# A graph layer's own products moved beside the main loop, its gathers re-paced, and its normalization placed behind the loop

## The chip, the cores and the metric

The kernel runs on one core of one Trainium2 chip. The metric is the device time in microseconds of one launch. The core has five engines that run beside each other: TensorE (PE), VectorE (DVE), ScalarE (ACT), GpSimd (POOL) and SyncE (SP). SP only issues transfers; POOL here mainly issues indirect gathers.

## The reference

N = 6250 nodes with 128 numbers each (x), and E = 206250 edges (src, dst), sorted by dst. For each edge the message is a linear map of [x_dst, x_src - x_dst], and each node takes the maximum over its incoming edges:

```python
x_i = x[dst]
x_j = x[src]
feat = jnp.concatenate([x_i, x_j - x_i], axis=-1)
msg = feat @ W.T + b
out = jax.ops.segment_max(msg, dst, num_segments=x.shape[0])
out = jnp.where(jnp.isfinite(out), out, 0.0)
x = _layernorm(x + out, axis=-1)
```

The message splits into a part of the destination alone, A = x (W1 - W2)^T + b, and a part of the source alone, B = x W2^T. So out = A + max over the edges of B[src]. A is called the own product below.

## The kernel before

**Layout.** Node h * 50 + l lies in partition h (0 to 124) at position l (0 to 49). Positions are taken in 13 groups of 4 (GROUPS, the last has 2). Edges of a node are found by counting in the sorted dst, so that each node's up to 64 source keys are fetched by an indirect gather: one gather for each position l, 50 in all (L543), each of which needs its column of `pos_i`.

**Head (0 to about 103 us).** SP loads windows of dst, src and all of x in five chunks. PE and ACT transpose x into `xT`, compute B, and split B in three bf16 parts (`parts`). SP writes B to a table in HBM. DVE (`count_dve`, L991) and ACT (`count_act`) count positions in three pieces of l: 0 to 7, 8 to 23, 24 to 49. POOL gathers the keys of a piece once `s_pos` says that the piece is counted. DVE sorts the keys of piece 0 (`order_keys`, L1059 and L1060), and `place_tiles` turns them into bits.

**Main loop (about 108 to 864 us).** The table is also cut in 50 tiles by the source's position. For each group g and each tile t PE makes a one-hot code (`dot`, L817), ACT takes it to SBUF (L680), and PE multiplies it with the three parts (`pick`, L831). So PE picks, for each node, its one edge into that tile. Two tiles are a pair; there are 25 pairs in a group and 325 in all. DVE takes the running maximum of a pair (`next_max`, L1323), from two PSUM buffers `p_pair`: pair n + 2 can start only when the maximum of pair n is done. PE, ACT and DVE step each other on semaphores. Between tiles 40 and 46 of a group PE also turns the bits of the next group (`turn_bits`, L805).

**Beside the loop on DVE.** `between()` calls `next_max` between two steps of the sorts of pieces 1 and 2, of `make_list` and of `place_tiles`. The code of DVE is one stream, so the order of this work is fixed: prepare(1), place(1), prepare(2), make_list, take_list, place(2). Until place(1) is done only the pairs of groups 0 and 1 exist, so the stream stops at reached = 45 there.

**Gathers.** An edge beyond the first one of a node into the same tile can't be picked. Up to 8 such edges a node are gathered from the table by POOL (`gather_static`, L556), one block of 8 gathers for each position; more of them go through a list over all partitions (14 blocks, folded by L1269), whose result is written to `history` by SP and gathered back (7 blocks `ends`). In order the 71 blocks are: 31 static (positions 0 to 30), 14 list, 5 static (31 to 35), 7 ends (6 of 8 gathers and one of 2), 14 static (36 to 49). Four buffers (`RING`) hold the blocks, so block k is gathered only when block k - 4 is folded. Behind block 25 (`WINDOW_AT = 26`) POOL first waits for `look_i` out of `make_list` and gathers three windows of the list (L577). DVE folds a block into M in `serve()`, which `next_max` calls by a pace:

```python
while served[0] * BLOCK_TIME + 7 < reached[0] and can_serve():
    serve()
```

With `BLOCK_TIME = 4.9` block k is folded when `reached`, the count of pairs taken so far, passes 4.9 k + 7. What is left behind pair 325 is folded in the tail.

**Tail (864 to 959 us).** x is loaded again (its place was used for bits), PE transposes it again (L871) and computes the own products with the bias (L881, L884), DVE adds them, adds x, and takes means and variances (`finish`, L1398 to L1414), ACT takes the root and scales (L721, L706), and SP writes the groups. While blocks are left, DVE alternates between a fold and a group whose positions are complete. A check for unsorted input ends the program; its slow path isn't taken here.

Of the kernel before, what the change touches and what calls it, by code (L numbers as in the profile page):

```python
# [5 lines left out]
P = 128  # L6
F32 = mybir.dt.float32
# [14 lines left out]
def build(nc, x, src, dst, W, b, out):  # L22
# [25 lines left out]
    ACT_LO = list(range(10, LO + 1, 2))  # L48
    KEYS = 64
# [17 lines left out]
    STATIC_1, STATIC_2 = 31, 36  # L67
    WINDOW_AT = 26
# [27 lines left out]
    rest_counts = nc.dram_tensor("rest_counts", [P], F32, kind="Internal").ap()  # L96
    history = nc.dram_tensor("history", [LOWEST_ROW + P, D], F32, kind="Internal").ap()
# [11 lines left out]
    with ExitStack() as ctx:  # L109
# [34 lines left out]
        b_row = carve(big, 29696, [GROUP * D])  # L144
        minus_bf = carve(mid, 57088, [P], BF16)
        xT_end = [carve(big, 32768 + i * 2048, [GROUP * HI]) for i in range(2)]
# [17 lines left out]
        running = [carve(mid, 16384 + i * SLOTS * D * 4, [SLOTS, D]) for i in range(2)]  # L164
        hot = [carve(mid, 26624 + i * 1024, [GROUP * HI], BF16) for i in range(4)]
# [49 lines left out]
        fold_tmp = sb("fold_tmp", [P, D])  # L215
# [67 lines left out]
        s_x_again = sem("s_x_again")  # L283
# [24 lines left out]
        s_pA = sem("s_pA")  # L308
        s_pxT_end = sem("s_pxT_end")
        s_xT_end = sem("s_xT_end")  # L310
# [92 lines left out]

        def turn_tiles(k):
            return k * TURN, min((k + 1) * TURN, LO)

        @block.sync
        def _(sp):
            for h0, h1 in ((1, 113), (113, HI)):
                sp.dma_start(dst_hi[h0:h1, :], windows_of_dst(h0, h1)).then_inc(s_dst_hi, 16)  # L410
            sp.dma_start(dst_pad[0:E].rearrange("(p k) -> p k", k=PER_HI),
                         dst.rearrange("(p k) -> p k", k=PER_HI)).then_inc(s_pad, 16)
            sp.dma_start(w_sb, W).then_inc(s_w, 16)
            sp.wait_ge(s_tails, 3)
            sp.dma_start(bass.AP(tensor=dst_pad.tensor, offset=E, ap=[[PAD, P - 1], [1, PAD]]),
                         tail_dst[0:P - 1, :]).then_inc(s_pad, 16)
            src_main = src[0:(P - 1) * EDGE_COLS].rearrange("(p k) -> p k", k=EDGE_COLS)
            for p0, p1 in ((0, 112), (112, P - 1)):
                sp.dma_start(src_i[p0:p1, :], src_main[p0:p1, :]).then_inc(s_src, 16)
            sp.dma_start(src_i[P - 1:P, 0:E - (P - 1) * EDGE_COLS],  # L420
                         src[(P - 1) * EDGE_COLS:E].rearrange("(a k) -> a k", a=1)).then_inc(s_src, 16)
            for c in range(CHUNKS):
                for h0, h1 in HI_SPLIT:
                    sp.dma_start(x_sb[h0:h1, CHUNK_LO[c]:CHUNK_LO[c + 1], :],
                                 x_rows[h0:h1, CHUNK_LO[c] * D:CHUNK_LO[c + 1] * D]).then_inc(s_x[c], 16)
            sp.wait_ge(s_zeros, 1)
            zero_cols = zeros.bitcast(I32)[:, 0:STRIDE // 16]
            for at, n in ((0, 1), ((HI + 1) * STRIDE, P + LOOKS - HI - 1)):
                sp.dma_start(rests[at:at + n * STRIDE].rearrange("(a k) -> a k", a=16 * n), zero_cols[0:16 * n, :]
                             ).then_inc(s_rest_zero, 16)  # L430
# [15 lines left out]
            for c in range(CHUNKS):  # L446
                sp.wait_ge(s_B, CHUNK_GROUPS[c + 1])
                for h0, h1 in HI_SPLIT:
                    sp.dma_start(table_tiles(h0, h1, CHUNK_LO[c], CHUNK_LO[c + 1]),
                                 M[h0:h1, CHUNK_LO[c]:CHUNK_LO[c + 1], :]).then_inc(s_table[c], 16)  # L450
# [1032 lines left out]
```

## Time and profile before

| | us |
|---|---|
| timed runs | 962.12 and 969.85, median 965.99 |
| the profiled execution's own time | 960.31 |
| its span | 958.6 |
| busy: PE, DVE, POOL, ACT | 724.3, 788.1, 644.0, 535.0 |
| granted TensorE clock, mean | 0.885 |

The time of the profiled execution is 1.7 us more than its span. The profile's columns are: start in us from the span's start and duration in us in a timeline, busy time and mean ns in a list of groups, and in brackets how long the engine had been idle and what released it.

### The profile page before, as it was taken

To read this page: it belongs to the slowest core of one execution; us is meant where nothing else is said; L and a number is where in the kernel's file an instruction comes from. 1 tells how busy PE (TensorE), PEld (TensorE's weight loads), DVE (VectorE), ACT (ScalarE), POOL (GpSimd) and SP (SyncE) were. 2 spreads that over 40 slices of the span, in tenths; PEclk is the share of its full clock that TensorE was granted. 3 is DMA by queue.
4 is the path that set the end of the run, shared out by engine and by line. 5 is a ranking of instruction groups with operands and counts; after the bars stand their busy time and mean duration, and the time that the engine had idled before them with its cause. 6 is when DMAs were issued, how large, how long until landed. Compare 5 with 4: busy or idle time off the path is not lost.

```text
span 958.6 us, 11731 instructions
## 1 busy us (share of the span) xinstructions
PE 724.3 (76%) x3193; PEld 354.2 (37%) x3193; DVE 788.1 (82%) x1425; ACT 535.0 (56%) x892; POOL 644.0 (67%) x648
## 2 busy tenths in 40 slices
PE   3740598946868777777779888887899999978474
PEld 3630234313324333333334343432434444455242
DVE  5669699998999999997997877778676767777676
ACT  2990366633655535444547665666677777762234
POOL 6377777637777777724777777666677777777700
PEclk9775699987999979998999999999999999995555
DMA  8631111101111121101111332223211111452212
GB/s 228 194 91 14 38 50 48 48 18 46 47 47 48 48 47 44 39 20 36 47 48 53 97 97 94 88 90 97 85 50 55 51 50 53 126 114 63 74 49 62
DMA packets 33179, 64.47 MB, mean 67 GB/s; under 512 B 11511, under 2 KB 19378, under 8 KB 32847
## 3 DMA queue, kind: packets, MB, share of 16 engines
q0 software_dynamic: 19824, 38.82, 14.9%
q1 hardware_dynamic: 13287, 24.83, 8.7%
q8 instruction: 31, 0.51, 0.2%
q14 instruction: 37, 0.30, 0.1%
HBM read 49.08 MB, written 15.36 MB: 67 GB/s over the span
## 4 chain that ended last, share of the span: by engine, by line
PE 29%; DVE 24%; issue 7%; POOL 3%; ACT 2%; DMA 0%; DVEq 0%; ACTq 0%; POOLq 0%
PE p_pair L831 19%; DVE mid L1323 8%; PE p_dot L817 5%; DVE mid L1269 4%; POOL mid L556 3%; DVE mid L1250 2%; PE p_turn L805 2%; DVE mid L1127 1%; PE p_pair L884 1%; PE p_pair L881 1%; DVE mid L1129 1%; ACT mid L680 1%; DVE mid L1131 1%; DVE mid L1126 1%; DVE order L1211 0%
## 5 line engine op out<-in xcount | busy, mean ns | idle before, releaser
L831 PE MATMUL p_pair<-mid,parts_sb 126*128 126x500 bf16 (+1 forms) x1950 | 520.8, 378 | 115.9 <-DVE mid L1323 106.5
L680 ACT ACTIVATE mid<-p_dot,code_bias 126x500 bf16<-126x500 f32 (+1 forms) x650 | 428.2, 662 | 303.3 <-PE p_dot L817 302.7
L556 POOL DMA_INDIRECT mid<-table,stage x400 | 419.0, 1048 | 149.5 <-issue 116.4
L1323 DVE TENSOR_TENSOR mid<-mid,p_pair 128x1000 f32<-128x1000 f32 (+1 forms) x312 | 359.7, 1153 | 102.1 <-PE p_pair L831 82.3
L831 PEld LDWEIGHTS p_pair<-mid,parts_sb 126*128 126x128 bf16 x1950 | 157.9, 99 | 380.1 <-ACT mid L680 211.9
L817 PE MATMUL p_dot<-mid,code_w 126*126 126x500 bf16 (+3 forms) x650 | 245.1, 377 | 0.0
L556 POOL DMA_INDIRECT mid<-table,list_key x112 | 107.2, 957 | 42.4 <-issue 32.4
L817 PEld LDWEIGHTS p_dot<-mid,code_w 126*126 126x126 bf16 (+1 forms) x650 | 91.5, 141 | 68.5 <-issue 7.2
L543 POOL DMA_INDIRECT keys_sb<-keys_dram,pos_i x50 | 48.0, 960 | 33.8 <-DVE pos_i L1003 19.0
L1250 DVE TENSOR_TENSOR mid<-mid 125x512 f32<-125x512 f32 x100 | 55.6, 556 | 14.6 <-DMA mid<-table,stage 12.8
L1059 DVE TENSOR_TENSOR order<-order 125x256 int16<-125x256 int16 (+2 forms) x126 | 57.1, 453 | 1.8
L556 POOL DMA_INDIRECT mid<-history,end_idx x50 | 48.0, 960 | 15.2 <-issue 15.2
L1060 DVE TENSOR_TENSOR order<-order 125x256 int16<-125x256 int16 (+2 forms) x126 | 53.9, 428 | 0.0
L805 PE MATMUL p_turn<-ident_bf,big 125*126 125x125 bf16 (+1 forms) x126 | 29.5, 357 | 17.5 <-DVE big L1217 17.5
L1269 DVE SCALAR_TENSOR_TENSOR mid<-mid,cap 128x128 f32<-128x128 f32 x112 | 39.4, 352 | 3.5
L881 PE MATMUL p_pair<-big,one_row 1*125 1x512 f32 (+1 forms) x26 | 25.7, 1090 | 20.2 <-ACT big L712 20.2
L672 ACT CAST mid<-p_turn 126x500 bf16<-126x500 f32 (+3 forms) x39 | 21.5, 552 | 34.3 <-PE p_turn L805 34.3
L805 PEld LDWEIGHTS p_turn<-ident_bf,big 125*126 125x126 bf16 (+1 forms) x126 | 31.4, 319 | 22.3 <-DVE big L1217 17.9
L721 ACT ACTIVATE mid<-mid,eps 125x4 f32<-125x4 f32 (+1 forms) x13 | 3.9, 297 | 56.4 <-DVE mid L1414 56.4
L805 PE MATMUL p_turn<-ident_bf,mid 125*126 125x125 bf16 (+1 forms) x24 | 6.0, 386 | 33.9 <-DVE mid L1217 32.6
L884 PEld LDWEIGHTS p_pair<-big 128*125 128x125 f32 x100 | 22.2, 325 | 18.7 <-issue 18.7
L996 DVE TENSOR_SCALAR_CACHE_REDUCE junk_dve<-mid,thr 125x448 int16<-125x448 int16 (+6 forms) x29 | 19.0, 656 | 9.5 <-DMA mid<-dst_pad,start_i 8.5
(236 smaller groups left out, 530.7 us busy)
## 6 DMA issues: line engine op xcount, KB each, us to landing
history<-mid SPq DMA_DIRECT2D x14, 512.0 KB, 2.7
mid<-table,stage POOLq DMA_INDIRECT x400, 2.5
big<-in_x_dram SPq DMA_DIRECT2D x1, 2800.0 KB
out_dram<-M SPq DMA_DIRECT2D x12, 224.0 KB
big<-in_x_dram SPq DMA_DIRECT2D x3, 672.0 KB
table<-M SPq DMA_DIRECT2D x3, 672.0 KB
mid<-table,list_key POOLq DMA_INDIRECT x112, 2.5
mid<-in_dst_dram SPq DMA_DIRECT2D x1, 1078.0 KB
```

Of the source, the lines that this page charges most:

```text
L543: pool.indirect_dma_start(out=keys_sb[:, l, :], out_offset=None, in_=keys_dram.rearrange("(e a) -> e a", a=1), in_offset=bass.IndirectOffs ...
L556: pool.indirect_dma_start(out=rows[k % RING][:, u, :], out_offset=None, in_=source, in_offset=bass.IndirectOffsetOnAxis(ap=index, axis=0)) ...
L680: act.activation(hot[n % 4][0:CODES, 0:w], p_dot[n % 2][0:CODES, 0:w], ACT.Relu, bias=code_bias[0:CODES, 0:1]).then_inc(s_hot, 1)
L805: mm = pe.matmul(p_turn[0:(t1 - t0) * BITS, (l - l0) * HI:(l - l0 + 1) * HI], bits_bf[h][0:HI, t0:t1, :, l - PIECES[h][0]].rearrange("p t ...
L817: pe.matmul(p_dot[n % 2][0:CODES, 0:w], code_w[0:(t1 - t0) * BITS, t - t0, :], turned[g % 2][k][0:(t1 - t0) * BITS, 0:w], start=True, stop ...
L831: mm = pe.matmul(p_pair[pair % 2][:, t % 2, 0:w], parts[m][0:CODES, LO - 1 - t, :], hot[n % 4][0:CODES, 0:w], start=(m == 0), stop=(m == 2))
L881: pe.matmul(p_pair[0][0:HI, g % 2, 0:(l1 - l0) * D], one_row[0:1, 0:HI], b_row[0:1, 0:(l1 - l0) * D], start=True, stop=False, skip_group_c ...
L1059: mark(dve.tensor_tensor(z0, a0, a1, ALU.max))
L1060: mark(dve.tensor_tensor(z1, a0, a1, ALU.min))
L1250: chain(dve.tensor_tensor(r[:, 0:n, :], r[:, 0:n, :], r[:, n:2 * n, :], ALU.max))
L1269: dve.scalar_tensor_tensor(out=running[j % 2][:, u, :], in0=earlier, scalar=cap[:, c:c + 1], in1=rows[k % RING][:, u, :], op0=ALU.min, op1 ...
L1323: dve.tensor_tensor(a, a, p_pair[pair % 2][:, :, 0:w], ALU.max).then_inc(s_maxed, 1)
```

## The change

- **Own products.** They are no longer computed in the tail. `project_own` computes those of group i from the `xT` of the head, into `p_turn`: for each of 4 positions a product of the bias with a row of ones, and one of `xT` with `wdT`. PE does it inside the main loop, behind `pick` of tiles 14, 20, 26 and 32 of groups 0, 1, 2 (four each) and behind tile 14 of group 3. ACT copies each (`take_own`), SP writes it to a new tensor `own` in HBM. `make_list` waits until all are written.
- **Tail.** PE's transposes and products of the tail and the second load of x go. SP loads x and `own` group by group into four slots, and a slot is filled again once its group is normalized. `finish` is split in `finish_sum` and `finish_stats`; a group is finished once its blocks are folded and its maximum is taken, and none before the main loop ends.
- **Pace and blocks.** `BLOCK_TIME` goes from 4.9 to 4.5, `WINDOW_AT` from 26 to 28, and the static blocks split at position 35 instead of 36: 31 static, 14 list, 4 static, 7 ends, 15 static.
- **x.** Only chunks 0 and 1 of x (positions 0 to 19) are loaded where all five were; chunks 2 to 4 are issued behind the write of the keys.
- **Positions.** Those of piece 0 are signalled in three steps, (0, 2), (2, 5) and (5, 9), and POOL waits for each position's own step. The product with `factor` is left out for them.

```diff
+    FIRST_POS = [(0, 2), (2, 5), (5, 9)]
-    STATIC_1, STATIC_2 = 31, 36
-    WINDOW_AT = 26
+    STATIC_1, STATIC_2 = 31, 35
+    WINDOW_AT = 28
-    BLOCK_TIME = 4.9
+    OWN_AT = (14, 20, 26, 32)
+    FINISH_SLOTS = 4
+    BLOCK_TIME = 4.5
+    X_EARLY = 2
...
+        def own_at(g, t):
+            if t in OWN_AT:
+                i = g * len(OWN_AT) + OWN_AT.index(t)
+                return i if i < GROUPS else None
+            return None
...
 # sync
+            sp.dma_start(b_row[0:1, :], b.rearrange("(a d) -> a d", a=1)).then_inc(s_b, 16)
...
-            for c in range(CHUNKS):
+            for c in range(X_EARLY):
+                load_x(c)
...
             sp.dma_start(keys_dram[0:P * EDGE_COLS].rearrange("(p k) -> p k", k=EDGE_COLS), keys16
                          ).then_inc(s_keys_out, 16)
+            for c in range(X_EARLY, CHUNKS):
+                load_x(c)
...
+            for g in range(GROUPS):
+                l0, l1 = group_lo(g)
+                sp.wait_ge(s_own_out, g + 1)
+                sp.dma_start(own[:, l0 * D:l1 * D], own_out[g % 2][0:HI, 0:(l1 - l0) * D]).then_inc(s_own[g % 2], 16)
...
+            def load_group(g):
+                l0, l1 = group_lo(g)
+                i = g % FINISH_SLOTS
                 for h0, h1 in HI_SPLIT:
+                    sp.dma_start(x_in[i][h0:h1, 0:l1 - l0, :], x_rows[h0:h1, l0 * D:l1 * D]).then_inc(s_finish_in[i], 16)
+                    sp.dma_start(own_in[i][h0:h1, 0:l1 - l0, :], own[h0:h1, l0 * D:l1 * D]).then_inc(s_finish_in[i], 16)
             def write_out(again):
+                for g in range(FINISH_SLOTS):
+                    load_group(g)
                 for g in range(GROUPS):
...
+                    if g + FINISH_SLOTS < GROUPS:
+                        load_group(g + FINISH_SLOTS)
 # gpsimd
             for h, (l0, l1) in enumerate(PIECES):
-                pool.wait_ge(s_pos, h + 1)
                 for l in range(l0, l1):
+                    pool.wait_ge(s_pos, len(FIRST_POS) + h if h else 1 + [l >= z for a, z in FIRST_POS].count(True))
 # scalar
+            def take_own(g):
+                w = (group_lo(g)[1] - group_lo(g)[0]) * D
+                act.wait_ge(s_pown, g + 1)
+                if g >= 2:
+                    act.wait_ge(s_own[g % 2], 16 * (g // 2))
+                act.copy(own_out[g % 2][0:HI, 0:w], p_turn[0:HI, 0:w]).then_inc(s_own_out, 1)
...
+                    if own_at(g, t - 3) is not None:
+                        take_own(own_at(g, t - 3))
 # tensor
+            def project_own(g):
+                l0, l1 = group_lo(g)
+                for l in range(l0, l1):
+                    out_l = p_turn[0:HI, (l - l0) * D:(l - l0 + 1) * D]
+                    pe.matmul(out_l, one_row[0:1, 0:HI], b_row[0:1, :], start=l == l0, stop=False, skip_group_check=True)
+                    mm = pe.matmul(out_l, xT[:, l, :], wdT, start=False, stop=True, skip_group_check=True)
+                mm.then_inc(s_pown, 1)
...
+                    if own_at(g, t) is not None:
+                        pe.wait_ge(s_turned, (g + 1) * TURNS)
+                        pe.wait_ge(s_own_out, own_at(g, t))
+                        project_own(own_at(g, t))
                     if n + 2 < GROUPS * LO:
                         dot(n + 2)
...
-            own_part(0)
 # vector
+            def first_places():
+                for n, (a, z) in enumerate(FIRST_POS):
+                    count_dve(a, z)
+                    dve.tensor_tensor(pos_i[0:HI, a:z], lo_count[0:HI, a:z], near[0:HI, a:z], ALU.add
+                                      ).then_inc(s_pos, 1)
...
             def make_list():
                 dve.wait_ge(s_falls, 1)
+                for i in range(2):
+                    dve.wait_ge(s_own[i], 16 * len(range(i, GROUPS, 2)))
...
+            def can_finish(g):
+                if g == GROUPS:
+                    return False
+                l1 = group_lo(g)[1]
+                last = max(k for k in range(BLOCKS) if not is_list(k) and not is_ends(k) and static_lo(k) < l1)
+                return taken[0] > g and served[0] > max(last, BLOCK_ENDS + (l1 - 1) // SLOTS)
...
-            while finished < GROUPS:
+            while summed < GROUPS:
                 if served[0] < BLOCKS:
                     serve()
-                ready = BLOCKS - served[0] <= max(LO - group_lo(finished)[1], 0) and served[0] >= BLOCK_LAST
-                if ready:
-                    dve.wait_ge(s_folded, served[0])
-                    finish(finished, 0)
-                    finished += 1
+                if can_finish(summed):
+                    finish_sum(summed, 0)
+                    if summed:
+                        norm_factors(summed - 1, 0)
+                    finish_stats(summed, 0)
+                    summed += 1
```

## Rows read from the trace of the kernel before

**Rows 1.** Timeline of POOL, 205 to 912 us: first gathers of stretches, and the last gather.

```profile
205.31 1.32 POOL L556 DMA_INDIRECT mid<-table,stage  x1 [16.86 <-DVE stage L1087]
...
439.25 0.94 POOL L577 DMA_INDIRECT mid<-rests,look_i  x1 [23.28 <-DVE look_i L1156]
...
444.37 0.94 POOL L556 DMA_INDIRECT mid<-table,stage  x1 [0.30 <-issue]
...
499.61 0.94 POOL L556 DMA_INDIRECT mid<-table,list_key  x1 [0.30 <-issue]
...
770.04 0.94 POOL L556 DMA_INDIRECT mid<-table,stage  x1 [1.37 <-DVE M L1240]
...
910.62 0.94 POOL L556 DMA_INDIRECT mid<-table,stage  x1 [0.30 <-issue]
```

**Rows 2.** Waits of POOL, 445 to 911 us: total, times, longest.

```profile
POOL mid L556 <- DVEq L1273: 16.8, 9, 4.4
```

**Rows 3.** Chain of waits in the tail, at a granted clock of 0.50: start, us, what.

```profile
922.25 2.00 PE p_pair L884 x8
```

**Rows 4.** Timeline of DVE: last maximum, and groups of the tail.

```profile
864.18 0.68 DVE L1323 TENSOR_TENSOR mid<-mid,p_pair 128x500 f32<-128x500 f32 x1 [0.49 <-PE p_pair L831]
...
865.88 0.42 DVE L1240 TENSOR_TENSOR M<-M,p_M 125x256 f32<-125x256 f32 x1 [0.58 <-PE p_M L841]
...
915.01 0.69 DVE L1398 TENSOR_TENSOR M<-M,p_pair 125x512 f32<-125x512 f32 x1
...
943.35 0.69 DVE L1398 TENSOR_TENSOR M<-M,p_pair 125x512 f32<-125x512 f32 x1 [0.19 <-PE p_pair L884]
...
947.60 0.39 DVE L1398 TENSOR_TENSOR M<-M,p_pair 125x256 f32<-125x256 f32 x1
```

**Rows 5.** Timeline of PE in the head, products in f32 at full clock.

```profile
24.16 1.04 PE L764 MATMUL p_pair<-mid,big 128*125 128x128 f32 x8
```

**Rows 6.** Timeline of DVE in groups 0 and 1.

```profile
126.00 1.20 DVE L1323 TENSOR_TENSOR mid<-mid,p_pair 128x1000 f32<-128x1000 f32 x1
...
129.17 1.19 DVE L1323 TENSOR_TENSOR mid<-mid,p_pair 128x1000 f32<-128x1000 f32 x1
...
149.72 1.19 DVE L1323 TENSOR_TENSOR mid<-mid,p_pair 128x1000 f32<-128x1000 f32 x1
...
150.82 0.41 DVE L1059 TENSOR_TENSOR order<-order 125x512 int16<-125x512 int16 x1
...
151.49 1.18 DVE L1323 TENSOR_TENSOR mid<-mid,p_pair 128x1000 f32<-128x1000 f32 x1
...
153.57 1.20 DVE L1323 TENSOR_TENSOR mid<-mid,p_pair 128x1000 f32<-128x1000 f32 x1 [0.23 <-PE p_pair L831]
```

**Rows 7.** PE: its timeline at the turn of bits, and its waits, 102 to 205 us.

```profile
151.69 0.93 PE L805 MATMUL p_turn<-ident_bf,mid 125*126 125x125 bf16 x4
...
PE p_pair L831 <- DVE mid L1323: 7.5, 7, 1.3
```

**Rows 8.** Waits of PE, 205 to 500 us.

```profile
PE p_pair L831 <- DVE mid L1323: 66.3, 56, 5.8
```

**Rows 9.** Timeline of DVE around a list fold, 600 to 608 us.

```profile
600.02 1.20 DVE L1323 TENSOR_TENSOR mid<-mid,p_pair 128x1000 f32<-128x1000 f32 x1 [0.59 <-PE p_pair L831]
601.13 3.06 DVE L1269 SCALAR_TENSOR_TENSOR mid<-mid,cap 128x128 f32<-128x128 f32 x8
604.40 2.42 DVE L1323 TENSOR_TENSOR mid<-mid,p_pair 128x1000 f32<-128x1000 f32 x2 [0.21 <-DVE mid L1269]
607.49 1.20 DVE L1323 TENSOR_TENSOR mid<-mid,p_pair 128x1000 f32<-128x1000 f32 x1 [0.66 <-PE p_pair L831]
```

**Rows 10.** Timelines of the head: DVE, POOL and DVE.

```profile
58.63 0.19 DVE L1002 TENSOR_TENSOR lo_count<-lo_count,factor 125x26 f32<-125x26 f32 x1 [6.99 <-ACT mid L647]
...
66.22 2.90 POOL L548 TENSOR_TENSOR mid<-mid 128x1612 int32<-128x1612 int32 x1
...
66.43 2.84 DVE L1059 TENSOR_TENSOR order<-order 125x256 int16<-125x256 int16 x1
```

More of the change, by code:

```diff
@@ L96, in build @@
     rest_counts = nc.dram_tensor("rest_counts", [P], F32, kind="Internal").ap()
+    own = nc.dram_tensor("own", [HI, LO * D], F32, kind="Internal").ap()
     history = nc.dram_tensor("history", [LOWEST_ROW + P, D], F32, kind="Internal").ap()
@@ L164, in build @@
         running = [carve(mid, 16384 + i * SLOTS * D * 4, [SLOTS, D]) for i in range(2)]
+        own_out = [carve(mid, 45056 + i * 2048, [GROUP * D]) for i in range(2)]
         hot = [carve(mid, 26624 + i * 1024, [GROUP * HI], BF16) for i in range(4)]
@@ L282, in build @@
         s_x = [sem(f"s_x{c}") for c in range(CHUNKS)]
-        s_x_again = sem("s_x_again")
+        s_finish_in = [sem(f"s_finish_in{i}") for i in range(FINISH_SLOTS)]
         s_w = sem("s_w")
@@ L307, in build @@
         s_B = sem("s_B")
-        s_pA = sem("s_pA")
-        s_pxT_end = sem("s_pxT_end")
-        s_xT_end = sem("s_xT_end")
+        s_pown = sem("s_pown")
+        s_own_out = sem("s_own_out")
+        s_own = [sem(f"s_own{i}") for i in range(2)]
         s_table = [sem(f"s_table{c}") for c in range(CHUNKS)]
@@ L402, in landed, with finish_loads @@
             return 16 * sum(gathers(i) for i in range(k % RING, k + 1, RING))
+        def own_at(g, t):
[3 more added lines that the diff above has]
+            return None
+        def finish_loads(g, again):
+            i = g % FINISH_SLOTS
+            return 16 * 2 * SPLITS * (again * len(range(i, GROUPS, FINISH_SLOTS)) + g // FINISH_SLOTS + 1)
         def turn_tiles(k):
             return k * TURN, min((k + 1) * TURN, LO)
-        @block.sync
@@ L989, in _, with count_dve @@
             dve.tensor_tensor(keys16, tile_f, src_f, ALU.add).then_inc(s_keys16, 1)
-            def count_dve(h):
-                l0, l1 = PIECES[h]
-                for l in range(l0 + 1, l1 + 1):
-                    if l not in ACT_LO:
+            def count_dve(l0, l1):
+                for l in range(l0, l1):
+                    if l and l not in ACT_LO:
                         at, to = max(PER_LO * l - NEAR, 0), PER_LO * l + NEAR
@@ L1008, in _ @@
             dve.wait_ge(s_dst_lo, 16)
-            for h in range(len(PIECES)):
-                count_dve(h)
+            first_places()
+            for h in range(1, len(PIECES)):
+                places(h)
             first_low = -(-(NEAR + 1) // PER_LO)
@@ L1313, in take_max @@
                 dve.wait_ge(s_taken, g + 1)
+                taken[0] = g + 1
             def gather_max(g, q):
@@ new lines, in finish_stats, with norm_factors @@
+            def finish_stats(g, again):
+                l0, l1 = group_lo(g)
+                rows_in = x_in[g % FINISH_SLOTS]
+                for l in range(l0, l1):
+                    s = dve.bn_stats(stats[0:HI, l, :], rows_in[0:HI, l - l0, :])
+                chain(s)
+                for l in range(l0, l1):
+                    s = dve.bn_aggr(mean_var[0:HI, l, :], stats[0:HI, l, :])
+                s.then_inc(s_var, 1)
+            def norm_factors(g, again):
+                l0, l1 = group_lo(g)
+                dve.wait_ge(s_std, again * GROUPS + g + 1)
+                chain(dve.reciprocal(rstd[0:HI, l0:l1], std[0:HI, l0:l1]))
+                dve.scalar_tensor_tensor(out=shift[0:HI, l0:l1], in0=mean_var[0:HI, l0:l1, 0], scalar=-1.0,
+                                         in1=rstd[0:HI, l0:l1], op0=ALU.mult, op1=ALU.mult).then_inc(s_shift, 1)
```

993 lines of the change are left out of this document (478 added, 515 removed).

## The prediction

> **What bounds the kernel now.** I read POOL's timeline first. From 444.37 to 910.62 us POOL issues gathers almost without a break [rows 1]; of its waits in that stretch 16.8 us in nine pieces are for a buffer that DVE had not folded yet [rows 2]. Taking off the 0.3 us that lie between any two gathers, that is 14.1 us of real idling in 466. The main loop ends earlier: the last maximum starts at 864.18 [rows 4]. So the tail waits for two things in turn: for POOL until 910.62, with five groups finished meanwhile, and then for PE, whose own products run at half clock, 2.00 us for the four positions of one group [rows 3], about as much again for the bias, and the transposes. DVE itself needs only 4.25 us for a group (943.35 to 947.60, with 0.19 us of waiting ahead of it) [rows 4]. Ahead of all that lies one large idle time of POOL: 23.28 us until `look_i` at 439.25 [rows 1], and DVE, which has no idle time to speak of there, sets `look_i`: PE waits 66.3 us for it between 205 and 500 [rows 8].
>
> So the end is set by a chain: DVE up to `look_i`, then POOL's gathers, then the tail. I work the new chain out in that order. All times are on the profiled execution's span, 958.6.
>
> **Part 1: the head.** The keys are gathered earlier, as the first positions are out after one count and the write of the keys no longer lies behind all of x. But DVE begins to sort only when ACT's last count is in, at 58.63 [rows 10], and that end of ACT's counts depends on neither. Chunk 2 of x, now behind the keys, has some 15 us until PE wants it; if it comes late, ACT's chain slips by that much. What POOL gains it gives back: it already idles 16.86 us at 205.31 for piece 1's `stage` [rows 1], and that wait grows. I cost the head at nothing, in both directions. One item could give a little: POOL's subtraction at 66.22 held a DVE instruction for 2.84 us [rows 10], some 2.6 more than its neighbours take. POOL reaches it some 8 us earlier, about 58.3 to 61.2, just when DVE starts at 58.63 with an instruction of the same kind. Bounds: 0 and -2.6 us. I take 0, as the two still overlap. The Trainium skill, GPSIMD Engine Reference, Specifications, says that GpSimd shares its SBUF interfaces with VectorE and that they contend when VectorE has two SBUF inputs; by it the stall moves and isn't gone, as I take it.
>
> **Part 2: own products in groups 0 and 1.** At full clock four positions of x (eight instructions of 128 columns) take 1.04 us [rows 5]; with the bias's four the same again, so 2.08 us of PE for each of the 13. In groups 0 and 1 PE and DVE both need 1.77 us a pair (149.72 to 151.49) [rows 6], DVE with 1.1 us of maximum and 0.67 us of sorting (150.82 to 151.49). As pair n + 2 starts at the end of the maximum of n, PE can be at most 0.67 us early. The row at 153.57 shows it: a turn of bits of 0.93 us ahead of that pair [rows 7] left DVE waiting 0.23 us [rows 6]. So each of the eight own products costs 2.08 - 0.67 = 1.41 us, if the lead has come back in between. What brings it back are the folds, about one in 4.5 pairs; PE waited seven times, 7.5 us in all [rows 7]. Bounds: 8 x 2.08 = 16.6 if the lead never comes back, 16.6 - 7.5 = 9.1 if all of PE's idling is used. I take 8 x 1.41 = **11.3 us**, and it is on the chain, since DVE's stream can't go past pair 45 without place(1). The five in groups 2 and 3 (10.4 us) fall into PE's 66.3 us of waiting [rows 8] and cost 0; without that cover it would be up to 10. ACT's 13 copies and SP's writes are small beside their idling. `make_list`'s new wait costs nothing: product 12 is computed at pair 82 and `make_list` comes at 89.
>
> The Trainium skill, FP8 and Floating Point Precision, TensorE Precision Notes, says that a true FP32 product takes four passes through the array. By it 8 x 128 x 4 columns at 2.4 GHz are an estimated 1.7 us, the eight would cost 3 us less, and the whole sum 3 us less; the row's 1.04 us for half of it speaks for my figure.
>
> **Part 3: the pace.** With 4.5 instead of 4.9, two more blocks are folded by `look_i` ((123 - 7)/4.9 gives 24, by 4.5 it gives 26). One costs DVE 129.17 - 126.00 - 1.77 = 1.40 us [rows 6], so **2.8 us**. In all six more are folded inside the loop. Later PE is the slower one, at 1.79 us a pair: a list fold, 3.06 us of DVE, costs the loop 607.49 - 600.02 - 3 x 1.79 = 2.1 us [rows 9] (the row with x2 is two pairs), 1.0 less than its work. A static fold of 1.4 us would cost 0.4 by that; bounds 0 and 1.4, I take 0.5 for each of the other four. So the loop's own end would be 864.18 + 11.3 + 2.8 + 2.0 = 880.3, for a last maximum.
>
> **Part 4: POOL's chain.** `look_i` releases POOL at 439.25 + 11.3 + 2.8 = 453.4. POOL is there by then: it starts block 8 at 205.31 + 11.3 = 216.6, took 210.7 us for 18 blocks (205.31 to 439.25 - 23.28), and has two more at 11.05 (five took 444.37 to 499.61), so 449.4 at the latest. Its wait shrinks from 23 to some 4 us and 22.1 us of gathers come ahead of it. Then [rows 1]:
> - windows 5.1 (439.25 to 444.37): 458.5
> - blocks 28 to 30, 3 x 11.05: 491.6
> - 14 list, 4 static and the ends: 499.61 to 770.04 is 270.4 with one static block more; less 14.1 and 1.1 us of waits and 10.1 for the block, 245.2: 736.8
> - 15 static, 119 gathers after the first at 140.58/111 = 1.267 us, 150.7: 887.5
> - waits for buffers, R. At block 45 POOL comes 17.5 us earlier than before. Its buffer is free at pair 192 instead of 208: 16 pairs of some 2.2 us (1.79 and a list fold's 2.1 in every 4.9), 36 us earlier, less 14.1 us of shift and 8.4 us for four list folds pulled ahead of it; 13.5 us, and 1.2 us of slack stood there. So R = 2.8. Bounds 0 and 14.1 (all of the old waits); I take **3**.
>
> The last gather starts at **890.5** instead of 910.62. This is the gain, 20 us.
>
> **Part 5: the tail.** By the new pace all 71 blocks are folded inside the loop (4.5 x 70 + 7 = 322 of 325). So DVE, and PE with it, wait in the last pairs for POOL, and no group is finished meanwhile. From the last gather to its fold 4.4 us (910.62 to 915.01); one half-size maximum 0.7; from the last maximum to the end of its transfer into M 2.1 (864.18 to 866.3); 12 groups at 4.25, 51.0; the half group and all behind it 11.0 (947.60 to 958.6) [rows 4]. Sum 69.2, against 48.0 before. PE's products are gone from it, but the overlap with POOL is gone too: this gives 21 us back. The slots in the tail are refilled three groups ahead, 12.75 us, for some 7 us of scaling, issue and landing; cost 0, and if the refill took 5 us longer than there is, a third of that for each of nine groups.
>
> **Sum:** 890.5 + 69.2 = 959.7, so **+1 us** on 958.6; 961.4 as a profiled time against 960.31. That run is 5.7 us below the median of 965.99 and 1.8 below the lower timed one; the three together average 964.1. I forecast **964 us**, no change.
>
> **Rivals.**
> - **The own products hide** in groups 0 and 1 (PE catches up in DVE's non-sort steps), and R is 0. For it: PE does idle 7.5 us there. Against: the 0.23 us of waiting behind a 0.93 us insertion. Last gather 890.5 - 14.3 = 876.2, end 945.4, 951 us in a timed run. Chance 0.17; if the stall at 61 us is also gone and PE's head is earlier by a few us, it passes 2%.
> - **The loop sets the end and not POOL**, if POOL runs nearer to 1.25 us a gather and waits less before `look_i`: last maximum 880.3, end 880.3 + 2.1 + 51.0 + 11.0 = 944.4, or 950 us. Against: it needs 14 us from POOL's chain, whose pitch hardly varied. Chance 0.08.
> - **Slower: own products cost double**, if the weight loads of bias and x in alternation stand in the open, or the clock is at its lower level of 1.2 GHz (4.1 us each, by twice the 2.00 us of [rows 3]). Groups 0 and 1 then cost 8 x (4.1 - 0.67) = 27.4, 16.1 more, all on the chain: 975.8, 981 us. It is slower than before from 2.2 us each on. Against: eight loads hid in 1.04 us at a granted clock of 1. Chance 0.14.
> - **The refill in the tail is late.** With landings of 7.5 us rather than 3, each of nine groups takes 0.6 us more: 970 us. Chance 0.04.
> - **The head doesn't stand still**: earlier keys and less traffic let DVE start before 58.63. Against: ACT, not a transfer, releases it. -5 us, 959 us. Chance 0.05.
>
> **Numbers.** The forecast has 0.52 with a range of its own of 955 to 975 (bounds of part 2 -2 and +5, of R -3 and +11). To leave no more than 2 in 10 out the range goes to 949 and 981. A change under 2% can hardly be told from none here, as the two timed runs differ by 0.8%. Faster by more than 2% (under 946.7) takes the first two rivals together or more: 0.12. Slower by more than 2% (over 985.3) takes the third at its worst with a full R: 0.09. Within 2%: 0.79.
>
> **What would show it.** `look_i`'s wait of POOL ends near 453, after under 8 us; the last gather starts near 890; DVE waits on gathers in the last ten blocks inside the loop; the first finish comes near 898 and groups follow at 4.25 us; DVE waits some 1.4 us for PE at eight pairs of groups 0 and 1. Wrong would be a last gather before 878 or after 902, or groups of 5 us in the tail.

## The result, and the profile after

The changed kernel takes **990.36 us** (990.31 and 990.40) against 965.99: ratio 1.027, interval 1.018 to 1.036. It is slower, clear of the spread; whether by more than 2% is not settled by these runs. Its profiled span is 988.5 us against 958.6. The forecast was 964 us, range 949 to 981. The missing 28.8 us of span (988.5 against the 959.7 of the sum) arise ahead of `look_i`; the rest of the sum held within 2.3 us.

Timeline of POOL, kernel after: the first gather of piece 1, the first of the window, the first behind the window and the last (start, duration, idle ahead and what ended it):

```profile
229.97 0.95 POOL L1154 DMA_INDIRECT mid<-table,stage  x1 [47.29 <-DVE stage L595]
...
483.99 0.94 POOL L1175 DMA_INDIRECT mid<-rests,look_i  x1 [20.23 <-DVE look_i L666]
...
487.74 0.94 POOL L1154 DMA_INDIRECT mid<-table,stage  x1 [0.30 <-issue]
...
918.76 0.94 POOL L1154 DMA_INDIRECT mid<-table,stage  x1 [0.30 <-issue]
```

Beside [rows 1]: `look_i` releases POOL 44.7 us later than before (483.99 against 439.25), where I had 14.1. From there to the last gather POOL takes 434.8 us (I had 437.1), and from the last gather to the end 69.7 (I had 69.2). So the question is what holds up DVE, which makes `look_i`.

Waits of DVE, kernel after, 102 to 205 us and then 205 to 500 us (total, times, longest):

```profile
DVE mid L834 <- PE p_pair L1444: 17.3, 8, 4.6
...
DVE mid L834 <- PE p_pair L1444: 21.9, 12, 3.2
```

Before, the same two waits were 0.7 and 6.6 us. PE still waits 52.6 us for DVE between 205 and 500 ([rows 8]: 66.3 before), and hides little behind it. Timeline of PE at the first own part, kernel after:

```profile
123.92 0.81 PE L1444 MATMUL p_pair<-mid,parts_sb 126*128 126x500 bf16 x3
124.65 0.48 PE L1399 MATMUL p_turn<-b_row,one_row 1*125 1x128 f32 x2
125.06 0.48 PE L1400 MATMUL p_turn<-big 128*125 128x128 f32 x2
125.48 0.48 PE L1399 MATMUL p_turn<-b_row,one_row 1*125 1x128 f32 x2
...
127.53 0.48 PE L1400 MATMUL p_turn<-big 128*125 128x128 f32 x2
127.85 0.38 PE L1430 MATMUL p_dot<-mid,code_w 126*126 126x500 bf16 x1
```

Read the starts: at the full clock the next product of two instructions starts 0.41 us after the last, whether that was one row deep (bias) or 128, so an own part takes 127.85 - 124.65 = **3.2 us** to the next dot, 3.3 for eight steps of 0.41. In the head of the kernel before the same products stand one behind the other [rows 5]; what follows that row:

```profile
25.04 0.38 PE L774 MATMUL p_pair<-parts_sb,mid 125*125 125x512 bf16 x1
25.26 0.59 PE L752 MATMUL p_pair<-ident,big 125*128 125x125 f32 x4
25.68 1.04 PE L764 MATMUL p_dot<-mid,big 128*125 128x128 f32 x8
```

The row of [rows 5] starts at 24.16 and lasts 1.04 us, but the next row starts 0.88 us after it (at 25.04): 0.22 us a product from start to start, not the 0.26 that the duration gives. So a step is 0.19 us longer in the own part. Timeline of DVE, the maxima behind the first two own parts:

```profile
128.97 1.20 DVE L834 TENSOR_TENSOR mid<-mid,p_pair 128x1000 f32<-128x1000 f32 x1 [3.21 <-PE p_pair L1444]
...
140.34 1.20 DVE L834 TENSOR_TENSOR mid<-mid,p_pair 128x1000 f32<-128x1000 f32 x1 [4.56 <-PE p_pair L1444]
```

The second is worse, because the granted clock fell within that own part. The same view of PE there:

```profile
135.43 0.48 PE L1400 MATMUL p_turn<-big 128*125 128x128 f32 x2
...
136.34 0.79 PE L1400 MATMUL p_turn<-big 128*125 128x128 f32 x2
...
138.77 1.46 PE L1444 MATMUL p_pair<-mid,parts_sb 126*128 126x500 bf16 x3
...
143.36 0.80 PE L1444 MATMUL p_pair<-mid,parts_sb 126*128 126x500 bf16 x3
```

A second, separate loss stands behind `place(1)`'s first steps. Timeline of DVE, kernel after:

```profile
241.56 1.22 DVE L760 TENSOR_TENSOR mid<-mid 125x512 f32<-125x512 f32 x2 [7.33 <-DMA mid<-table,stage]
```

This is block 8's fold. At 4.5 pairs a block it is due at pair 44, while its gathers begin only when piece 1's `stage` is out, and that is also about pair 44 (229.97). DVE stands 7.33 us until they have landed, with all of `place(1)` and `prepare(2)` queued behind it. Before it was due three pairs later, behind `place(1)`.

### The profile page after: what moved, and what is told of

Read it like the earlier page. It is cut to its first block and busy times, and to the rows that moved or that the text cites. A ratio compares the mean times of both kernels' runs of the same rounds, so it can differ in the third digit from the quotient of the medians.

```text
span 988.5 us, 11855 instructions
## 1 busy us (share of the span) xinstructions
PE 707.5 (72%) x3217; PEld 348.4 (35%) x3217; DVE 789.4 (80%) x1425; ACT 534.0 (54%) x892; POOL 640.2 (65%) x648
## 5 line engine op out<-in xcount | busy, mean ns | idle before, releaser
L1154 POOL DMA_INDIRECT mid<-table,stage x400 | 412.0, 1030 | 181.7 <-issue 119.6
L1444 PEld LDWEIGHTS p_pair<-mid,parts_sb 126*128 126x128 bf16 x1950 | 159.9, 100 | 382.3 <-ACT mid L1278 206.7
L1154 POOL DMA_INDIRECT mid<-table,list_key x112 | 109.5, 978 | 34.1 <-issue 33.8
L1141 POOL DMA_INDIRECT keys_sb<-keys_dram,pos_i x50 | 47.9, 958 | 26.3 <-issue 13.7
L567 DVE TENSOR_TENSOR order<-order 125x256 int16<-125x256 int16 (+2 forms) x126 | 54.7, 434 | 1.7
L568 DVE TENSOR_TENSOR order<-order 125x256 int16<-125x256 int16 (+2 forms) x126 | 53.9, 428 | 0.0
L1400 PE MATMUL p_turn<-big 128*125 128x128 f32 x100 | 25.7, 341 | 0.0
L1399 PE MATMUL p_turn<-b_row,one_row 1*125 1x128 f32 x100 | 24.6, 326 | 0.0
L1365 PE MATMUL p_pair<-mid,big 128*125 128x128 f32 x52 | 10.0, 351 | 16.8 <-ACT big L1220 16.8
```

The costliest lines, as they stand in the source:

```text
L567: mark(dve.tensor_tensor(z0, a0, a1, ALU.max))
L568: mark(dve.tensor_tensor(z1, a0, a1, ALU.min))
L1141: pool.indirect_dma_start(out=keys_sb[:, l, :], out_offset=None, in_=keys_dram.rearrange("(e a) -> e a", a=1), in_offset=bass.IndirectOffs ...
L1154: pool.indirect_dma_start(out=rows[k % RING][:, u, :], out_offset=None, in_=source, in_offset=bass.IndirectOffsetOnAxis(ap=index, axis=0)) ...
L1400: mm = pe.matmul(out_l, xT[:, l, :], wdT, start=False, stop=True, skip_group_check=True)
L1444: mm = pe.matmul(p_pair[pair % 2][:, t % 2, 0:w], parts[m][0:CODES, LO - 1 - t, :], hot[n % 4][0:CODES, 0:w], start=(m == 0), stop=(m == 2))
```

## The experiments

The ratios are against runs of the kernel before on the same chip: median 962.65 us for e1 to e4, 963.76 for e5 to e8, 962.95 for e9 to e12. The columns ahead of the timed one come from one profiled execution of each kernel. The views read in each: the start of pair 44 (end of groups 0 and 1), the start of POOL's first window gather (`look_i`), POOL's last gather, and the tail from it to the end of the span.

| kernel | pair 44 | `look_i` | last gather | tail | timed, us | ratio to before |
|---|---|---|---|---|---|---|
| before | 208.3 | 439.3 | 910.6 | 48.0 | | |
| after | 233.0 | 484.0 | 918.8 | 69.7 | 990.36 | 1.027 |
| e1 no own products | 208.8 | 451.0 | 888.6 | 70.7 | 960.95 | 0.996 [0.993, 0.999] |
| e2 bias first | 221.4 | 465.6 | 906.4 | 69.9 | 973.04 | 1.009 [1.007, 1.011] |
| e3 block 8 later | 235.1 | 476.3 | 913.9 | 70.0 | 985.80 | 1.021 [1.016, 1.027] |
| e4 own in groups 2, 3 | 208.7 | 476.1 | 916.9 | 69.8 | 986.92 | 1.022 [1.016, 1.027] |
| e5 pace of before | 236.4 | 475.7 | 953.2 | 45.8 | 1003.13 | 1.042 [1.039, 1.045] |
| e6 own in idle places | 207.8 | 451.8 | 888.5 | 69.7 | 961.91 | 0.998 [0.996, 0.999] |
| e7 = e6, block 8 later | 209.1 | 443.7 | 879.5 | 69.5 | 953.10 | 0.990 [0.987, 0.993] |
| e8 = e6, pace of before | 208.2 | 439.3 | 915.2 | 45.8 | 963.66 | 1.000 [0.998, 1.002] |
| e9 = e7, last blocks behind loop | 208.2 | 442.8 | 880.1 | 57.6 | 941.01 | 0.977 [0.973, 0.980] |
| e10 bias one ahead | 227.5 | 472.9 | 909.9 | 69.3 | 981.04 | 1.019, a single run |
| e11 before, new pace | 209.2 | 444.1 | 879.5 | 80.9 | 961.45 | 0.997 [0.995, 1.000] |
| e12 = e11, last blocks behind loop | 209.9 | 445.1 | 880.4 | 76.8 | 958.82 | 0.994 [0.992, 0.997] |

e2's profiled execution took 978.13 us, the longest of its eleven. What it has over the median lies behind `look_i`: 440.8 us to the last gather, 434.8 in after.

**e1: own products left out.** All copies, transfers and waits stay; in place of the eight products stands one in bf16, so the own term and the bias are missing from the output.

```diff
 def project_own(g):
-    for l in range(l0, l1):
-        ...bias product, product of xT[:, l, :]
+    pe.matmul(p_turn[0:HI, 0:(l1 - l0) * D], ident_bf[0:HI, 0:HI], parts[0][0:HI, l0:l1, :]..., start=True, stop=True)
```

> The kernel after, with the own products left out: for each of the 13 groups the eight f32 products are replaced by one bf16 product of the same 512 columns, so the own term and the bias are missing from the output. All copies, transfers and waits stay. Theory (the f32 products' time on PE, 3.3 us each at full clock and up to 4.2 us at a lower one, is most of the late look_i): groups 0 and 1 come back to the pace of before (25 us), groups 2 and 3 give some 8 us, so look_i's wait ends near 450 instead of 482.6, the last gather starts at 888 to 893 instead of 918.8, and a timed run takes about 962 us (958 to 968). Rival (the pace and the first groups' folds are what delays look_i, the products only fill time in which DVE would wait anyway): look_i stays later than 465 and the time stays above 975 us.

960.95 us, and `look_i` at 451.0: as the theory had it. The eight parts of groups 0 and 1 cost 233.0 - 208.8 = 24.2 us, the five later ones 484.0 - 451.0 - 24.2 = 8.8. What remains to before's 439.3, 11.7 us, is block 8's wait, two folds and 0.5 us at pair 44.

**e2: the bias products ahead of the others. e10: each bias product one place ahead of its own.**

```diff
 # e2
     for l in range(l0, l1):
         pe.matmul(out_l, one_row[0:1, 0:HI], b_row[0:1, :], start=l == l0, stop=False, ...)
-        mm = pe.matmul(out_l, xT[:, l, :], wdT, start=False, stop=True, ...)
+    for l in range(l0, l1):
+        mm = pe.matmul(out_l, xT[:, l, :], wdT, start=False, stop=True, ...)
 # e10: bias(l0); then for each l: bias(l + 1), product(l)
```

> The kernel after, with the four bias products (one row deep) of a group ahead of its four products of x, instead of each beside its own. Theory (the change between a product one row deep and one 128 rows deep keeps the weight load from being hidden, 0.41 us a product against 0.26 us in the head): an own part takes 2.1 to 2.3 us instead of 3.29, groups 0 and 1 give back 8 x 1.1 = 9 us, groups 2 and 3 some 2 more: about 980 us (976 to 983). Rival (a new weight for every product costs this beside bf16 work, in whatever order): an own part stays at 3.2 to 3.3 us, 990 us.

> The kernel after, with the bias product of a position one place ahead of the product of x before it: products of one row and of 128 rows still follow each other (5 changes in a row of eight products instead of 7), but two products that follow each other never write the same columns of PSUM. Theory (the change of depth costs 0.15 to 0.17 us, as the next weights aren't loaded beside the running product): an own part takes 2.1 + 5 x 0.16 = 2.9 us. Rival (the second product on the same columns has to wait for the first): an own part takes 2.1 us as with the bias products first.

Timeline of PE at the first own part, e2 and then e10:

```profile
125.21 1.13 PE L1399 MATMUL p_turn<-b_row,one_row 1*125 1x128 f32 x8
126.27 1.14 PE L1402 MATMUL p_turn<-big 128*125 128x128 f32 x8
127.25 0.38 PE L1432 MATMUL p_dot<-mid,code_w 126*126 126x500 bf16 x1
```

```profile
125.08 0.70 PE L1398 MATMUL p_turn<-b_row,one_row 1*125 1x128 f32 x4
125.71 0.48 PE L1405 MATMUL p_turn<-big 128*125 128x128 f32 x2
126.12 0.48 PE L1398 MATMUL p_turn<-b_row,one_row 1*125 1x128 f32 x2
...
127.35 0.70 PE L1405 MATMUL p_turn<-big 128*125 128x128 f32 x4
127.89 0.38 PE L1436 MATMUL p_dot<-mid,code_w 126*126 126x500 bf16 x1
```

Same products, same columns: 2.04 us in e2 (127.25 - 125.21), 2.81 in e10, 3.20 in after. In e10 consecutive products never write the same columns, so the rival (the second waits for the first) falls: it is the change between one row and 128 rows of weights. e2 has one such change, e10 five and after seven, and each one more costs 0.19 us: (2.81 - 2.04)/4 and (3.20 - 2.04)/6. That is the 0.41 against 0.22 of the starts again. The two kinds of product also read different tiles. A change of tiles alone, from 125 rows to 128, costs nothing in the head: two products of 125 columns from 25.26 to 25.68.

Expected were 2.9 for e10. e2 is 17 us faster than after where 10 were expected. Of the eight parts' 24.2 us 12.6 are left: 8 x 1.16 us less work is 9.3. The other 2.3 go with the granted clock, which fell once in groups 0 and 1 of after and not in e2; e10, where it did not fall there either, leaves 2.4 in the same way (18.7 us for eight parts, 3.1 less work). The five later parts cost 2.0 us in e2 (244.2 us from pair 44 to `look_i`, 242.2 in e1), where they cost 8.8 in after.

**e3: no block from 8 on folded before pair 50.**

```diff
+def due(k):
+    return max(k * BLOCK_TIME + 7, 50 if k >= 8 else 0)
-while served[0] * BLOCK_TIME + 7 < reached[0] and can_serve():
+while due(served[0]) < reached[0] and can_serve():
```

> The kernel after, but no block from 8 on is folded before pair 50, so that DVE does not wait for block 8, whose gathers begin only when piece 1's stage is out. Theory (the faster pace puts block 8's fold ahead of place(1), and DVE stands 7.3 us for its rows at 241.6 us, in the chain up to look_i): look_i's wait ends 7 us earlier, near 475.5, and the time is 983 us (981 to 986). Rival (the wait only takes the place of a later one, as the fold has to be done anyway and PE sets the pace there): 990 us.

`look_i` comes 7.7 us earlier, the end 4.6: the theory, a little short at the end. Counted from pair 44 it is 9.8 us (251.0 in after, 241.2 in e3); up to pair 44 e3's execution lost 2.1 us more, with three falls of the clock instead of one. The same edit on e6 (e7) is worth 8.1 us at `look_i` and 8.8 in the timed runs.

**e4: the 13 own parts where PE waits most.**

```diff
-OWN_AT = (14, 20, 26, 32)
+OWN_AT = [(2, t) for t in range(4, 37, 4)] + [(3, t) for t in (3, 7, 11, 15)]
```

> The kernel after, with all 13 own parts in groups 2 and 3 (at tiles 4, 8, ... 36 of group 2 and 3, 7, 11, 15 of group 3), where PE waits 66 us in the kernel before. Theory (own parts cost in groups 0 and 1 since PE and DVE need the same time a pair there, and little where DVE's steps between two maxima are long): groups 0 and 1 come back to before's pace, 25 us earlier, and groups 2 and 3 take 0 to 8 us more; 969 us (962 to 976). Rival (an own part costs the chain its 3 us wherever it stands, as the clock is lower in groups 2 and 3 and the two tiles ahead are no cover): 985 to 992 us.

986.92 us: **my theory fell**. The rival's time stood, its price of 3 us a part did not. From pair 49 to 85 e4 takes 115.7 us (249.0 to 364.7) and e1 90.6: 25.1 us for 13 parts, 1.9 each. Timeline of DVE, e4, behind an own part in group 2:

```profile
266.63 1.20 DVE L833 TENSOR_TENSOR mid<-mid,p_pair 128x1000 f32<-128x1000 f32 x1
267.75 0.60 DVE L566 TENSOR_TENSOR order<-order 125x832 int16<-125x832 int16 x1
268.28 0.58 DVE L567 TENSOR_TENSOR order<-order 125x832 int16<-125x832 int16 x1
272.00 1.20 DVE L833 TENSOR_TENSOR mid<-mid,p_pair 128x1000 f32<-128x1000 f32 x1 [3.14 <-PE p_pair L1443]
```

Here DVE's sorting step between two maxima is 1.0 us and its maximum 1.1. PE may begin pair n + 2 when the maximum of n ends and is needed two steps and one maximum later: 1.0 + 1.1 + 1.0 = 3.1 us, of which its own pair takes 1.79. So by this rule 1.3 us are free at one place, and a part of 3.29 leaves 2.0; 1.9 was measured as a mean. The single waits vary: DVE has 14 in this stretch, 0.2 to 3.8 us, 23.8 in all, and in the row shown the clock fell just behind the own part (1.46 us for the three products of `pick` at 272.10, 0.80 at full clock).

e4 alone doesn't show that it is the place that counts, and not the sum of PE's waits in the stretch. Waits of PE between the same two pairs (49 and 85), e1, after and e4:

```profile
PE p_pair L1442 <- DVE mid L834: 17.2, 19, 3.0
...
PE p_pair L1444 <- DVE mid L834: 10.7, 11, 2.6
...
PE p_pair L1443 <- DVE mid L833: 1.9, 4, 1.2
```

Of the 66.3 us only 17.2 lie here. In e4 they are nearly used up: 13 x 3.29 = 42.8 less 15.3 is 27.5 us, so the sum, too, would have forecast a loss of this size. after decides it: its five parts are 16.5 us, which 17.2 us of waiting could hold, yet the stretch is 9.4 us longer than in e1 (100.0 against 90.6) and PE still waits 10.7.

With groups 0 and 1's step of 0.67 the same rule gives 0.65 free and 2.64 a part, 21.1 for eight; the other 3 us are in the two long waits behind the part at the lower clock (4.56, then 1.22).

**e6: the own parts where PE is idle in one piece**, groups 0 to 7 between the head and the first turn of bits, groups 8 to 12 while DVE runs `place(1)`, bias first. **e7:** with block 8 later as well.

```diff
+OWN_HEAD, OWN_TILE = 8, (1, 40)
 # tensor, ahead of the first turn_bits; ACT copies in the same order
+for own_g in range(OWN_HEAD):
+    if own_g >= 2:
+        pe.wait_ge(s_own_out, own_g - 1)
+    project_own(own_g)            # into p_dot[own_g % 2]
 # and at tile 40 of group 1, ahead of turn_bits(2, 0), groups 8 to 12 into p_turn and p_M in turn
```

> The kernel after with the own parts where PE has nothing else to do: groups 0 to 7 between the head and the first turn of bits (PE waits 32.9 us there), groups 8 to 12 at tile 40 of group 1, where PE waits 25.8 us for place(1); the bias products first, two PSUM tiles in turn. Theory (an own part costs only what exceeds the time in which PE is waiting at that place): as the kernel without own products, 961 us (957 to 966), with 208.8 us at pair 44. Rival (the two places are filled up, as PE runs there at its lower clock after idling, and eight parts of 4 to 5 us exceed 33 us, or the transfers out of them hold up keys and table): 970 us and more.

> The kernel of the own parts in PE's idle places, and with it no block from 8 on folded before pair 50. Theory (the wait for block 8 and the own parts are separate terms of look_i): 7 to 8 us less than with the idle places alone at look_i, 5 to 8 us less at the end, 954 us (950 to 958). Rival (with DVE that much earlier POOL is the bound and DVE only waits for it in the last pairs): the same 961 us as with the idle places alone.

Both as the theory had them. Timeline of PE, e6, first and last own product in the head and what follows:

```profile
71.07 2.06 PE L1405 MATMUL p_dot<-b_row,one_row 1*125 1x128 f32 x8 [0.35 <-ACT parts_sb L1237]
...
101.02 2.07 PE L1408 MATMUL p_dot<-big 128*125 128x128 f32 x8
103.85 1.15 PE L1426 MATMUL p_turn<-ident_bf,mid 125*126 125x125 bf16 x4 [0.77 <-ACT mid L1297]
```

PE is busy all of that time at a granted clock of 0.50, 4.0 us a part, so eight fill the gap to the last microsecond (after, the bits were turned at 103.67). Pair 44 is back at 207.8.

**e5 and e8: the pace of before**, on after and on e6.

```diff
-STATIC_1, STATIC_2 = 31, 35
-WINDOW_AT = 28
-BLOCK_TIME = 4.5
+STATIC_1, STATIC_2 = 31, 36
+WINDOW_AT = 26
+BLOCK_TIME = 4.9
```

> The kernel after with the pace of before (4.9 pairs a block, the window after 26 blocks, 36 static blocks in all); own parts and head stay. Theory (the pace costs DVE a wait of 7.3 us for block 8 and two folds of 1.4 us ahead of look_i, and takes the overlap of finishing and gathers away, while POOL's later work is no shorter): look_i's wait ends near 482.6 - 10 = 472.5 or, since POOL has two blocks less to do before it, at DVE's time alone; the last gather starts near 910.6 + 32 = 943 with five groups finished meanwhile, and the tail of 48 loses some PE time: 985 to 990 us, so the pace was worth nothing here, its 10 us in look_i being paid by the 20 us of gathers that it pulls ahead. Rival (the pace alone is the loss, and own parts would fit without it): below 975 us.

> The kernel of the own parts in PE's idle places, with the pace of before (4.9, 26, 36). Theory (POOL's gathers after look_i set the end as before, and the tail is shorter as DVE finishes a group in 4.25 us without PE): last gather at 905 to 910, tail 44 to 48 us after it, 955 us (950 to 960). Rival (the pace of after is what makes the gathers end early): above 965 us.

Both are slower than I expected: e5 by 13 us over the upper bound of 990, e8 by 9 over 955, between the theory and the rival. On after the new pace is worth 12.8 us, so the theory that it was worth nothing there fell. In e5 `look_i` is only 8.3 us earlier than in after (the theory said 10), and POOL then waits 21.1 us for buffers of the list stage, so the last gather is 34 us later for a tail 24 us shorter. e8 has before's pair times to 0.2 us up to pair 44 and the same `look_i`, 439.3; I had expected the last gather at 905 to 910, it came at 915.2 (POOL waits 20.2 us for list buffers, 16.8 before), and the tail is 45.8 us against 48.0. So the new head gives nothing that can be seen, and taking PE's products out of the tail gives 2 us in a tail broken up by gathers. With the own parts in idle places the new pace gives 1.8 us as the change has it (e6 against e8) and 10.6 with block 8 later (e7 against e8).

**e11 and e12: the same pace, and the deferral of e9, on the kernel before**, own products in the tail. **e9:** e7 with blocks 67 to 70 folded behind the loop.

```diff
 def due(k):
-    return max(k * BLOCK_TIME + 7, 50 if k >= 8 else 0)
+    return GROUPS * PAIRS if k >= 67 else max(k * BLOCK_TIME + 7, 50 if k >= 8 else 0)
```

> The kernel before with the pace of after alone (4.5, the window after 28 blocks, 35 static blocks in all) and no block from 8 on folded before pair 50; own products stay in the tail. Theory (the gain of the good version comes from the pace, and own products in the tail cost next to nothing, as DVE needs 4.25 us for a group there as well): look_i, last gather and loop as with own parts in idle places, 953 to 958 us. Rival (in a tail that is not broken up by gathers PE, at half its clock, needs longer for a group than DVE, and it is that which the own parts' move saves): groups at 5 us or more, 962 to 970 us.

> The same on the kernel before, with blocks 67 to 70 folded behind the loop. Theory of a free own product: 942 to 947 us, as with the moved own parts. Rival (PE sets the group in the tail): 950 to 960 us.

> The kernel of the own parts in PE's idle places with no block from 8 on folded before pair 50, and with it blocks 67 to 70 folded behind the loop instead of in it. Theory (in the last pairs DVE stands 11 us for the gathers of the last four blocks, and no group is finished meanwhile): the loop ends near 867 instead of 885, the folds of the last blocks stand between the first four finished groups, whose rows need none of them, and from the end of the loop it takes 62 us and 7 us of folds: a span of 938 instead of 949, 942 us timed (938 to 947). Rival (the finished groups wait for the last gathers or for the loads of x): 950 us and more.

e11 came near the rival (961.45). So neither half pays alone: moved own products with the old pace gain 0.1 us on their own runs of before (e8), the new pace with block 8 later and the products left in the tail 1.5 (e11), both together 10.7 (e7). Timeline of DVE, two neighbouring groups in the tail, after and then e11:

```profile
932.32 0.73 DVE L866 COPY_PREDICATED big<-mid 125x512 f32<-125x512 int32 x1
...
936.66 0.73 DVE L866 COPY_PREDICATED big<-mid 125x512 f32<-125x512 int32 x1
```

```profile
904.00 0.73 DVE L1412 COPY_PREDICATED big<-mid 125x512 f32<-125x512 int32 x1
...
908.83 0.73 DVE L1412 COPY_PREDICATED big<-mid 125x512 f32<-125x512 int32 x1
```

4.34 us a group without PE, 4.83 with PE, which is busy 52.19 of the 55 us from 895 to 950 at a granted clock of 0.50. My reason for e11 ("4.25 us for a group there as well") rested on one pair of rows before, its last. In e11 DVE also waits 5.34 us for PE ahead of the first group; this and some 0.5 us at each of the others make up the tail's 11.4 us over e7's. Against e7 the whole is 8.4 us in timed runs (their runs of before differ by 0.8): this is what it is worth to have the products out of the tail once they cost nothing elsewhere. e7 also has the new head and the loads of x by group; neither was taken away alone.

e9 is the fastest, **941.01 us**, 2.3% under before (interval 2.0 to 2.7%) and 5% under after, as forecast. Waits of DVE, e7 from 843 to 886, and e9 from 862 to 930 (all that there is):

```profile
DVE mid L764 <- DMA mid<-table,stage: 11.2, 4, 3.8
DVE mid L838 <- PE p_pair L1455: 7.8, 11, 1.2
```

```profile
DVE mid L838 <- PE p_pair L1455: 2.0, 4, 0.5
DVE M L754 <- PE p_M L1465: 0.6, 1, 0.6
```

In e9 no wait for a gather is left, from 780 us on; the folds stand between finished groups. On the kernel before the same edit gave only 2.6 us (e12, 958.82, within the rival's bounds). From 780 us on DVE had waited 13.7 us for gathers in e11, 11.1 of them at once, and in e12 this one is left:

```profile
DVE mid L1250 <- DMA mid<-table,stage: 11.1, 1, 11.1
```

It lies at 844 to 856 us, while the DMA engines were 0.82 busy from 840 to 860. The kernel before loads x again in one piece in that stretch; in e9 it comes group by group and the share stays at the gathers' own 0.2. That the load delays the gather is read from this coincidence; no run took the load away alone, and in before, which has the same load there (DMA engines 0.57 busy), DVE waits for no gather.

## Why the prediction was wrong, step by step

- **Part 1, head at nothing: held.** Pair 1 starts at 114.4 us against 114.8, and e8 follows before to 0.2 us. POOL's gain did go into its next wait (47.29 us at 229.97).
- **Part 2, the price of an own part: the step that failed first, and the largest.** I had 2.08 us; bias and product in alternation took 3.20 to 3.29, and the eight parts of groups 0 and 1 cost 24.2 us instead of 11.3. The 2.08 itself was twice the duration of a row (1.04), where starts give 0.88; that e2 comes out at 2.04 is luck, as it has one change of depth in it. The rival "own products cost double" named just this, weight loads in the open by alternation or a lower clock, and priced groups 0 and 1 at 27.4 us; 24.2 were measured. I had argued against it with the head's eight hidden loads, which are all of one depth. That row didn't show the case in question.
- **Part 2, five parts hidden in PE's 66.3 us of waiting: wrong.** They cost 8.8 us. Only 17.2 of the 66.3 us lie where these parts stand, and the five used 6.5 of them: what counts is the slack at one place, some 1.3 us there. I had used that rule for groups 0 and 1 and not for groups 2 and 3. With the shorter parts of e2 the same five cost 2.0 us, so 6.8 of the 8.8 again come from the size of a part.
- **Part 2, four passes.** The Trainium skill, FP8 and Floating Point Precision, TensorE Precision Notes, gives four passes for a true FP32 product, from which I estimated 1.7 us a part. The trace agrees for products of one depth: eight at 0.22 us are 1.8. I had set the row's 1.04 us against it, which is a duration and not the distance to the next start.
- **Part 3, two folds ahead of `look_i`, 2.8 us: near, but a wait was missing that I had put at nothing.** e7 has `look_i` 4.4 us behind before, 0.8 of them at pair 44 already: 3.6 for the folds. In after, though, the new due time put block 8's fold in front of `place(1)`, before its gathers could have landed: DVE stood 7.33 us, and the cost at `look_i` is 7.6 us by e1, 8.1 by e7 and 7.7 by e3. I had counted what the added folds cost DVE and not whether their rows are there; the gather's start at 205.31 stood in [rows 1] and the due time is 8 x 4.5 + 7 = 43.
- **Part 4, POOL after `look_i`: held.** 434.8 us against 437.1; the waits for buffers that I took at 3 us were 0.3, as the list folds, due earlier, were done when POOL came.
- **Part 5, the tail: held.** 69.7 against 69.2, groups at 4.34 instead of 4.25.
- **The sum.** Ahead of `look_i` I had 14.1 us and 44.7 came: own parts 24.2 + 8.8 instead of 11.3 + 0, and the 11.7 that e1 keeps: folds 3.6 instead of 2.8, 0.5 at pair 44, and 7.6 for block 8 instead of 0. The range ended at 981 since it added the doubled price to the sum but neither of the other two. Had the parts taken 2.04 us and block 8 come later: e2's median is 971 us as a span, less 8.1 some 963, 3.5 over the sum. That is an estimate; these two edits weren't run together. Where the parts truly cost nothing (e7) the span is 949.0; the rival "own products hide" had 945.4.

The Trainium skill, TensorE: Matmul & The Clock Gate, Step-by-step: what each phase is for, says that PE pulls a weight load ahead of running matmuls when the row groups don't conflict or it goes to the background buffer. The runs fit it: products of one depth follow each other at 0.22 us although each has two loads of 0.18 us (the median of their rows), so loads lie beside products there. At a change of depth 0.19 us stand in the open, about one whole load, so there neither way seems to be taken. That is an inference from three orders of the same products, not a view of the buffer.

## What to carry to other kernels

Where two engines work in lockstep through two buffers, price an inserted piece against the slack of a single step (here twice the partner's other work plus one maximum less the engine's own pair), and against the waits of the stretch in which it stands, never against the engine's waits of the whole loop; put it where the engine is idle in one stretch. Where a pace is quickened, check for each step that it pulls forward whether its data can be there by then. And keep a few late folds for behind the loop, where finished groups fill the time in which the last gathers land.

## What the runs showed of the hardware

- A change between f32 products with one and with 128 rows of weights costs 0.19 us at the full clock, in either direction (0.41 us from start to start instead of 0.22, for products of 128 columns); one between 125 and 128 rows costs nothing that can be read. Order decides between 2.04, 2.81 and 3.20 us for the same eight products.
- Behind own parts in alternation the granted clock fell to half for some 4 to 7 us, though PE had been busy almost without a break: 135.8 to 143 us in after, three times between 138 and 162 us in e3; e2 and e10, with the same products in other orders, show none in groups 0 and 1. In e6 it fell within five own parts in a row, at 210.6 us. What brings it about was not tried apart.
- PE can be busy 52 of 55 us and stay at a granted clock of 0.50 (e11's tail).
